# Output product in split rounded parts beside the projections, maxima ahead of the attention's low part, mixed inputs and the residue's sum on GpSimd

## What was changed

- The output product is taken from high and low parts of the attention and of its weights, as three rounded passes. ScalarE's copy out of PSUM makes the high part; VectorE subtracts it for the low part, behind the maxima of the second head. The weights are split once, by ScalarE and GpSimd, in step 0.
- In a step, TensorE does the output product right behind the first two side jobs, then the third side job, and then the four turns together, where two turns stood between side jobs and the output product came behind the fourth.
- GpSimd makes the channel mix's two inputs and the residue's sum, which VectorE made; the factor 0.5 goes from that sum into the mix's value weights.
- The input's low part moves to the head of the step after, y one step forward at the end of the step, and some orders within a step change. The drain has one step fewer.

```diff
 PAIRS_PER = GROUP // 2
 
 WARM_UP = 10
-START, LAST = -4, 2 * STEPS - 1
+START, LAST = -4, 2 * STEPS - 2
 
 
 JOBS = ((("qk", 2), ("qk", 3), ("v", 0), ("v", 1)),
...
         wv = [sb("wv_hi", [E, HEADS, D], F32R), sb("wv_lo", [E, HEADS, D], F32R)]
         bias = sb("bias", [P, 3, PAIRS])
         wo = sb("wo", [P, PAIRS, E])
+        wo_parts = [sb("wo_hi", [P, PAIRS, E], F32R), sb("wo_lo", [P, PAIRS, E], F32R)]
         bo = sb("bo", [E, 1])
         bo_all = sb("bo_all", [E, 1])
         wr_sb, wk_sb, wv_sb = sb("mix_wr", [E, E]), sb("mix_wk", [E, E]), sb("mix_wv", [E, E])
+        wv_half = sb("mix_wv_half", [E, E])
         mu = sb("mu", [E, 2])
         ident = sb("ident", [P, P])
         mask = sb("mask", [P, CAUSAL])
...
         total = sb("total", [P, GROUP, QB])
         inv_total = sb("inv_total", [P, GROUP, QB])
         probsT = sb("probsT", [P, 2, GROUP, CAUSAL])
-        attnT = sb("attnT", [P, 2, PAIRS_PER, TOKENS])
+        attnT_hi = sb("attnT_hi", [P, 2, PAIRS_PER * TOKENS], F32R)
+        attnT_lo = sb("attnT_lo", [P, 2, PAIRS_PER * TOKENS], F32R)
 
         ps_head = [bank(f"ps_head{k}") for k in range(GROUP)]
         ps_attn = bank("ps_attn")
...
                     sync.dma_start(x_in[:], rows(s, 1)).then_inc(x_in_loaded, 16)
                 if s.number() == START:
                     load_weights()
-                if s.t == 3 and s.batch(-1):
+                if s.t == 2 and s.batch(-1):
                     wait(sync, y_done, s.count(1, 0))
                     sync.dma_start(outT[:, columns(s, -1)], y[:]).then_inc(y_free, 16)
-                if s.t == 3 and s.batch():
+                if s.t == 2 and s.batch():
 
                     sync.dma_start(x_res[:], xT[:, columns(s, 0)]).then_inc(x_res_loaded, 16)
 
...
                     wait(pool, var_done, s.count(1, 2))
                     wait(pool, xn_done, s.count(1, 1))
                     pool.tensor_tensor(rstd[:], var_eps[:], rsqrt_exp[:], ALU.pow).then_inc(rstd_done, 1)
+                if s.t == 0 and s.batch(-1):
+                    wait(pool, gated_done, s.count(1, 0))
+                    wait(pool, x_res_loaded, s.count(16, 0))
+                    pool.tensor_tensor(rest[:], gated[:], x_res[:], ALU.add).then_inc(residue_done, 1)
+                if s.t == 0 and s.batch():
+                    wait(pool, step_done, s.count(1, 1))
+                    wait(pool, side_done["mix_rk"], s.count(1, 0))
+                    for n in range(2):
+                        pool.tensor_tensor(x_mix[:, n, :], x_step[:], mu[:, n:n + 1].to_broadcast([E, TOKENS]),
+                                           ALU.mult).then_inc(scaled_done, 1)
+                    for n in range(2):
+                        wait(pool, scaled_done, s.count(2, n + 1))
+                        last = pool.tensor_tensor(x_mix[:, n, :], x_mix[:, n, :], xnT[:, 0:TOKENS], ALU.add)
+                    last.then_inc(mix_done, 1)
                 if s.t == 2 and s.batch():
                     wait(pool, relu_done, s.count(1, 1))
                     pool.tensor_tensor(k_act[:], k_relu[:], k_relu[:], ALU.mult).then_inc(k_act_done, 1)
...
                 norm_head(s, 1)
                 if s.number() == -1:
                     split_weights(len(CHUNKS) - 1)
+                if s.number() == 0:
+                    pool.wait_ge(wo_hi_done, 1)
+                    pool.tensor_tensor(wo_parts[1][:], wo[:], wo_parts[0][:].bitcast(F32),
+                                       ALU.subtract).then_inc(wo_split, 1)
 
             run(pool, step_work)
 
...
             for _ in range(WARM_UP):
                 pe.matmul(ps_attn[:, 0:P], ident[:], ident[:], start=True, stop=True)
 
-            def split_product(out, weights, acts):
+            def split_product(out, weights, acts, first=True, last=True):
                 parts = ((0, 0), (0, 1), (1, 0))
                 for n, (a, b) in enumerate(parts):
-                    mm = pe.matmul(out, weights[a], acts[b], start=(n == 0), stop=(n == len(parts) - 1))
+                    mm = pe.matmul(out, weights[a], acts[b], start=first and n == 0,
+                                   stop=last and n == len(parts) - 1)
                 return mm
 
             def side_work(s, i):
...
                     mm = pe.matmul(out[:, TOKENS:2 * TOKENS], wk_sb[:], x_mix[:, 1, :], start=True, stop=True)
                 elif kind == "mix_v":
                     wait(pe, k_act_done, s.count(1, 1))
-                    mm = pe.matmul(out[:, 0:TOKENS], wv_sb[:], k_act[:], start=True, stop=True)
+                    if s.number() is not None and s.number() < STEPS:
+                        pe.wait_ge(half_done, 1)
+                    mm = pe.matmul(out[:, 0:TOKENS], wv_half[:], k_act[:], start=True, stop=True)
                 mm.then_inc(side_done[kind], 1)
 
             def score_pair(s, j):
...
             def out_work(s):
                 u = s.back(3)
                 if u.batch():
-                    wait(pe, attnT_done, u.groups())
+                    wait(pe, attnT_split, u.groups())
+                    if u.number() is not None and u.number() == 0:
+                        pe.wait_ge(wo_split, 1)
                     if u.t == 0:
                         wait(pe, y_done, u.count(1, 0))
                         if u.number() == 0:
                             pe.wait_ge(bo_done, 1)
                     for j in range(PAIRS_PER):
-                        mm = pe.matmul(ps_out[:, 0:TOKENS], wo[:, PAIRS_PER * u.t + j, :], attnT[:, u.t % 2, j, :],
-                                       start=(u.t == 0 and j == 0), stop=(u.t == STEPS - 1 and j == PAIRS_PER - 1))
+                        pair = PAIRS_PER * u.t + j
+                        cols = slice(j * TOKENS, (j + 1) * TOKENS)
+                        mm = split_product(ps_out[:, 0:TOKENS], [w[:, pair, :] for w in wo_parts],
+                                           [a[:, u.t % 2, cols] for a in (attnT_hi, attnT_lo)],
+                                           first=pair == 0, last=pair == PAIRS - 1)
                     if u.t == STEPS - 1:
                         mm.then_inc(out_done, 1)
 
...
                     for k in (DVE_HEADS[-1], ACT_HEADS[-1]):
                         wait(pe, copied(k), u.copies(k))
                     wait(pe, v_ready, u.groups())
-                    wait(pe, attnT_done, u.back(1).groups())
+                    wait(pe, attnT_split, u.back(1).groups())
                     for j in range(PAIRS_PER):
                         first = j * TOKENS
                         for b, (queries, cols) in enumerate(((slice(first, first + TOKENS), slice(0, TOKENS)),
...
                         score_pair(s, j)
                 side_work(s, 0)
                 side_work(s, 1)
-                turn_head(s, 0)
-                turn_head(s, 1)
+                out_work(s)
                 side_work(s, 2)
-                turn_head(s, 2)
-                turn_head(s, 3)
+                for k in range(GROUP):
+                    turn_head(s, k)
                 side_work(s, 3)
                 if s.number() == 1:
                     pe.wait_ge(weights_in, 16 * WEIGHT_LOADS)
...
                         mm = pe.matmul(ps_out[:, 0:1], wo[:, p, :], bias[:, 2, p:p + 1],
                                        start=(p == 0), stop=(p == PAIRS - 1))
                     mm.then_inc(v_bias_done, 1)
-                out_work(s)
                 pv_work(s)
 
             run(pe, step_work)
...
                 u = s.back(3)
                 if u.batch():
                     wait(act, pv_done, u.groups())
-                    act.copy(attnT[:, u.t % 2, :, :], ps_attn[:]).then_inc(attnT_done, 1)
+                    act.copy(attnT_hi[:, u.t % 2, :], ps_attn[:]).then_inc(attnT_hi_done, 1)
                 exp_head(s, 0)
                 side_work(s, 0)
                 exp_head(s, 1)
                 side_work(s, 1)
                 exp_head(s, 2)
+                side_work(s, 2)
                 copy_head(s, 1)
-                side_work(s, 2)
                 exp_head(s, 3)
                 side_work(s, 3)
                 if s.number() == START:
...
                     act.wait_ge(small_in, 16 * SMALL_LOADS)
                 if s.number() == -2:
                     upper_weights(1)
+                if s.number() == 0:
+                    act.wait_ge(weights_in, 16 * WEIGHT_LOADS)
+                    act.mul(wv_half[:], wv_sb[:], 0.5).then_inc(half_done, 1)
+                    act.copy(wo_parts[0][:], wo[:]).then_inc(wo_hi_done, 1)
 
             run(act, step_work)
 
...
                     wait(dve, pv_done, u.back(2).groups())
                     dve.tensor_copy(probsT[:, u.t % 2, k, :], ps_head[k][:, 0:CAUSAL]).then_inc(probsT_dve, 1)
 
+            def split_attn(s):
+                u = s.back(3)
+                if u.batch():
+                    wait(dve, attnT_hi_done, u.groups())
```

(48 more changed lines are left out.)

## The program it belongs to

```python
xn = layernorm(x)                                   # 16 batches x 256 tokens x 128, eps 1e-5
# attention, 16 heads of 64
q, k, v = split(einsum('bse,ehd->bshd', xn, qkv_w) + qkv_b, 3)
logits = where(causal, einsum('bqhd,bkhd->bhqk', q, k) / sqrt(64), -0.7 * float32_max)
attn = einsum('bhqk,bkhd->bqhd', softmax(logits), v)
attn_out = einsum('bqhd,hde->bqe', attn, out_w) + out_b
# channel mix
x_prev = concat([zeros, xn[:, :-1]], axis=1)
xr, xk = mu_r * xn + (1 - mu_r) * x_prev, mu_k * xn + (1 - mu_k) * x_prev
ffn = sigmoid(xr @ W_r.T) * (square(relu(xk @ W_k.T)) @ W_v.T)
return x + attn_out + ffn                           # float32 throughout
```

## Baseline

| | before |
|---|---|
| time, median of 3 runs | 534.6 us (533.61 to 535.98) |
| the profiled execution: time, span | 531.62 us, 529.8 us |
| TensorE matmul busy | 518.7 us (98%) |
| TensorE weight loads busy | 438.5 us (83%) |
| VectorE busy | 380.9 us (72%) |
| ScalarE busy | 434.8 us (82%) |
| GpSimd busy | 164.5 us (31%) |
| TensorE's share of the chain that ended last | 92% |

### Its profile

How to read it: one execution, slowest core, us unless ns; L and a number is a source line. 1 busy time by engine, 2 the same in 40 slices (tenths; PEclk the granted TensorE clock), 3 DMA queues, 4 the chain that set the end, 5 groups by cost and what they waited for, 6 DMA issues and landing times.

```text
span 529.8 us, 16208 instructions
## 1 busy us (share of the span) xinstructions
PE 518.7 (98%) x4388; PEld 438.5 (83%) x4388; DVE 380.9 (72%) x2199; ACT 434.8 (82%) x1543; POOL 164.5 (31%) x339
## 2 busy tenths in 40 slices
PE   6999999999999999999999999999999999999996
PEld 5888888888888888888888888888888888888874
DVE  3877686786777677686786777777686776877772
ACT  4988887888888888887888888888887988888981
POOL 5432333233242232333232232232323332333231
PEclk9999999999999999999999999999999999999999
DMA  6000010100100000000000000000000000000000
GB/s 204 12 1 2 2 30 0 30 0 0 30 0 30 0 14 16 0 30 0 30 0 0 30 0 30 0 9 20 0 30 0 30 0 0 30 0 20 4 11 20
DMA packets 11455, 8.78 MB, mean 17 GB/s; under 512 B 1456, under 2 KB 11056, under 8 KB 11440
## 3 DMA queue, kind: packets, MB, share of 16 engines
q1 hardware_dynamic: 10864, 8.59, 5.4%
q10 hardware_dynamic: 576, 0.01, 0.1%
HBM read 6.50 MB, written 2.10 MB: 16 GB/s over the span
## 4 chain that ended last, share of the span: by engine, by line
PE 92%; ACT 2%; DVE 2%; issue 1%; DMA 1%; POOL 0%; ACTq 0%; POOLq 0%; DVEq 0%
PE ps_side L340 28%; PE ps_head L395 17%; PE ps_attn L439 17%; PE ps_head L409 15%; PE ps_out L421 10%; PE ps_side L378 2%; PE ps_side L382 1%; PE ps_side L379 1%; DMA bo<-out_b 1%; ACT probs L514 1%; PE ps_side L354 1%; ACT qk L489 1%; DVE scores L564 1%; PE ps_out L459 0%; POOL probs L305 0%
## 5 line engine op out<-in xcount | busy, mean ns | idle before, releaser
L514 ACT ACTIVATE probs<-scores,neg_top 128x128 f32<-128x128 f32 (+1 forms) x512 | 229.5, 454 | 66.2 <-DVE neg_top L564 66.2
L305 POOL TENSOR_TENSOR probs<-probs,inv_total 128x128 f32<-128x128 f32 (+1 forms) x256 | 124.5, 507 | 324.7 <-DVE inv_total L574 324.5
L564 DVE CUSTOM_DVE_ANT_0 scores<-ps_head,mask 128x128 f32<-128x128 f32 (+1 forms) x512 | 153.1, 354 | 71.4 <-issue 71.3
L409 PE MATMUL ps_head<-ident,probs 128*128 128x128 f32 x768 | 104.9, 272 | 0.7 <-POOL probs L305 0.4
L489 ACT ACTIVATE qk<-ps_side,bias 128x256 f32<-128x256 f32 x256 | 104.6, 460 | 0.9 <-PE ps_side L340 0.9
L590 DVE COPY probsT<-ps_head 128x384 f32<-128x384 f32 x192 | 99.9, 548 | 6.7 <-PE ps_head L409 5.0
L395 PE MATMUL ps_head<-qk 64*128 64x256 f32 (+1 forms) x1024 | 101.1, 337 | 0.2 <-ACT qk L489 0.2
L514 ACT ACTIVATION_READ_ACCUMULATOR probs<-scores,neg_top 128x1 f32 x512 | 100.7, 197 | 0.0
L439 PE MATMUL ps_attn<-probsT,v 128*64 128x256 f32 (+1 forms) x1024 | 97.3, 332 | 0.0
L395 PEld LDWEIGHTS ps_head<-qk 64*128 64x128 f32 x1024 | 83.2, 187 | 16.8 <-issue 10.4
L439 PEld LDWEIGHTS ps_attn<-probsT,v 128*64 128x64 f32 x1024 | 63.4, 136 | 39.6 <-DVE probsT L590 15.3
(11 more groups left out here) (72 smaller groups left out, 685.2 us busy)
## 6 DMA issues: line engine op xcount, KB each, us to landing
x_in<-x SPq DMA_DIRECT2D x16, 128.0 KB, 2.2
x_res<-xT SPq DMA_DIRECT2D x16, 128.0 KB, 2.3
outT<-y SPq DMA_DIRECT2D x16, 128.0 KB, 1.8
wqkv<-qkv_w SPq DMA_DIRECT2D x2, 384.0 KB, 5.0
wqkv<-qkv_w SPq DMA_DIRECT2D x1, 768.0 KB, 7.7
wo<-out_w SPq DMA_DIRECT2D x1, 512.0 KB, 7.9
mix_wr<-w_r SPq DMA_DIRECT2D x1, 64.0 KB, 6.6
mix_wk<-w_k SPq DMA_DIRECT2D x1, 64.0 KB, 6.3
```

The costliest lines, as they stand in the source:

```text
L305: last = pool.tensor_tensor(block_probs, block_probs, inv_total[:, k, b:b + 1].to_broadcast([P, width]), ALU.mult)
L409: mm = pe.transpose(ps_head[k][:, cols], probs[:, u.t % 2, k, cols], ident[:])
L514: last = act.activation(probs[:, s.t % 2, k, cols], scores[:, k, cols], ACT.Exp, bias=neg_top[:, k, b:b + 1], scale=-1.0, accum_out=total[ ...
L564: last = dve.tensor_tensor_reduce(scores[:, k, cols], ps_head[k][:, cols], mask[:, cols], -D ** -0.5, HIGHEST, ALU.add, ALU.min, neg_top[: ...
```

## Timing with the edit

New time over old: 0.9842, so faster.

The changed kernel took 526.65 us (median of 4 runs, 525.77 to 526.93) against 535.11 us for the kernel before beside it: ratio 0.9842, 95% interval 0.9815 to 0.9869, 8.5 us less.

The account below looks back on a forecast made before the run. The prediction took TensorE, busy 98% of the span, to set the pace. It summed 534.6 - 17 (passes and waits saved) + 5 (stalls) + 1.5 (drain), rounded down to 523 us, 80% between 515 and 531.

Parts of the forecast that it names:

- TensorE's shorter output product: Each step's output product: six rounded passes at about 0.71 us replace four full-precision passes at 0.86, 0.15 us less a step.
- the stall for the low part: Output product in the loop: TensorE waits 0.05 to 0.1 us for VectorE in each of 64 steps, 3 to 6 us.
- the wait in the first step alone: First step of a batch: the second value projection no longer waits for its bank, about 0.14 us saved.
- the value projection that now follows them: Value projection behind the rounded output product: saves a dearer first pass, 0.10 us in three steps of four.
- The drain: End of the kernel: the low part stands bare on the path, adding 1.5 us.
- The forecast's danger: Loop: low part 0.4 us late every step, 26 us against 17 saved, some 543 us; slower was given 0.07.

## Afterwards

### Why the prediction was right, and where its sum was not

The forecast was 523 us, between 515 and 531, faster with a chance of 0.85; 526.65 us came. The direction and the main mechanism hold, TensorE's shorter output product. The time is 3.6 us above the forecast: a gain of 8.5 us, against the kernel before beside it, where 11.6 were forecast.

**The main cause is the loop, and in it the rounded passes first.** A batch of the loop takes 30.87 us instead of 31.92, about 15 us over the batches. With the change complete but the output product left in full precision, a batch took 31.49 us and the kernel was no faster than before (ratio 1.001, 0.9979 to 1.0042): 0.62 us of the 1.05 are the passes. That is 4 steps x 0.15 us, the term that the prediction had read from four passes in 0.86 us against six of 0.12.

**The rest of the loop's gain, 0.43 us a batch, comes from places and orders.** Most of it lies in the side job that stands behind turns at the end of a step. In the kernel before, by the chain of a batch's first three steps:

```profile
268.95 0.94 PE ps_side L340 x6
...
277.35 0.57 PE ps_side L378 x2
...
285.80 0.32 PE ps_side L354 x2
```

In the changed kernel the same three jobs take 0.71, 0.43 and 0.22 us, together 0.47 us less, of which the stall for the low part takes 0.16 us back. In the kernel before, this job came to its bank too early: ScalarE's copy out of it ended at 268.87 and 277.17 us, and the job started at 268.92 and 277.23. With the product ahead of the turns the copy ends at 268.45, 0.63 us before the job's start at 269.08. The prediction had 0.14 us of this, for the wait in the first step alone.

The old kernel with the product, the turns and y at their new places and nothing rounded took 31.63 us a batch, and 530.44 us against 534.97 (ratio 0.9919); it lost 0.27 us a batch again to one late copy in the fourth step. How much a place can cost was seen with the rounded product back at the end of the step: 553.29 us. Then the job behind the projections waits 0.23 to 0.47 us for ScalarE to empty its bank, in each of the four steps.

**The step that failed in the loop: "the value projection that now follows them saves the dearer first pass too, 0.10 us in three steps of four".** The forecast charged the value projection, when it stands behind turns, with a first pass of 0.22 us instead of 0.12. There was nothing to save. Behind turns it took 0.70 us in the kernel before (0.78 in a batch's first step, where it waited for its bank); behind a product in full precision it takes 0.70 us, and behind a rounded one 0.70 to 0.71. In the timeline the first of its passes is longer from start to start (0.30 us) only because it starts early, over the tail of the product ahead of it; from job to job it costs nothing. The 0.30 us a batch from this was charged in error. That the loop still gained 1.05 us a batch, as much as the forecast had ahead of all stalls (1.04), is luck: the places brought what this term did not.

**The stall for the low part was sized too high.** Forecast: 0.05 to 0.1 us in each of 64 steps, 3 to 6 us. Measured: 0.16 us in the first step of a batch alone (0.87 against 0.71 us), about 2.5 us in all. The operation was sized right: 0.69 us for the estimated 0.7. VectorE reached it at 265.60, 2.35 us behind the start of the step's scores, just the distance that the forecast had read from this step of the kernel before. But this step is the tight one, and the forecast took it for all four: in the three others VectorE reached it 2.17 to 2.18 us behind the scores, and the product took its 0.71 us.

**What the sum left out is the start.** The change moves the input's low part to the head of the next step. In the loop that helps; ahead of the first batch it puts the operation behind three splits of weights on VectorE, and the first projection waits for it. The sum had no term for it, since only the loop and the drain were looked at. With this order put back for the first batch alone the kernel took 521.75 us, ratio 0.979 against 0.9842: about 2.8 us, with intervals of some 1.3 us on either side of each ratio. A kernel with the changed order, and GpSimd's new work back on VectorE, took 1.6 us more than that one, with a loop equally fast; and in the profiles of these two, whose loads landed alike (8.29 and 8.30 us), the order moved the first projection by 1.06 us. So it is worth 1 to 3 us.

The two profiles of before and after show more, 6.7 us up to the second batch. 1.7 us of it are small loads that landed at 9.74 us and not at 8.04, which differed from run to run. In the same profile three VectorE operations ahead of the projection took 0.82 to 0.83 us each and not 0.42, while GpSimd was at work: 1.2 us. TensorE's half clock until 18 us is in it as well: from the first projection to the one of the next step TensorE takes 5.07 us and not 3.46. It can't be charged to the order, since it came with the order put back too, and in the old kernel with the new places; of all the profiles only that of the kernel before doesn't have it. ScalarE's preparations (the halved and the rounded weights) add 1.15 us to the chain there, but a step earlier they brought nothing (ratio 0.98), because another wait took their place. How much of these stands in the median times, and how the rest of the start divides, was not settled.

**The drain was sized too low:** 1.5 us forecast, 2.4 measured, of which three bare low parts are 3 x 0.70 = 2.1.

**GpSimd's part is worth nothing in the loop.** With the mixed inputs and the residue's sum back on VectorE the four steps are the same to 0.01 us, and the kernel took 523.31 us, ratio 0.9815, at the edge of the changed kernel's interval (0.9815 to 0.9869). VectorE, at 82% then, still had room.

Put together: about 15 us gained in the loop, 0.62 x 15 = 9 of them by the passes, and 2.4 us given back in the drain; by subtraction the start gave back the 4 us that are left to 8.5. The forecast of 523 us had itself been rounded down from a sum of 524.1.

The forecast's danger, a low part 0.4 us late in every step for some 543 us, did not come.

### What to carry to other kernels

When an operation moves to another step of a software pipeline, read the steps ahead of the first batch as well as the loop: there it may stand behind one-time work. A job's place between two others can be worth more than its own speed, if it fills the time in which a third engine empties a bank; ask of each move what was standing there, and who needed the gap. And cost a row of passes from job to job, not by the first pass's own start to start.

### What the runs showed of the hardware that was not expected

- **VectorE's normalisation stands still while GpSimd works.** With the rounded weights made a step earlier, two of them took 2.49 us beside GpSimd's 2.36 us subtraction, and 0.55 us with GpSimd idle. The subtraction ran from 19.87 to 22.23, the two from 20.09 to 22.58. The Trainium skill, "SBUF — State Buffer", section "Who interferes with whom", says that such VectorE operations in their two-port modes and GpSimd share ports, and that the later one blocks until the other's whole instruction is over; the trace agrees. Over the whole kernel the mean of the 256-column normalisation rose from 349 to 406 ns as GpSimd got more to do, and with that work back on VectorE it was 349 ns again; the steps of the loop were equally long with either.
- **TensorE's clock falls in the start.** After its idle 5.96 us the granted clock is 0.50 (1.2 GHz) until 18 us, and a rounded pass takes 0.21 us from start to start and not 0.12. The Trainium skill, "TensorE: Matmul & The Clock Gate", section "What's actually happening", says that the slow level is the default and that activity releases it; the trace agrees. The fall came behind a wait of 2.20 us too, with the start's order put back; in the profile of the kernel before the passes kept their 0.12 us. In the run with the product in full precision the granted clock reads 1.00 in these stretches while the passes are 0.21 us apart, so their spacing is the surer sign.
